# Attention and feed-forward in one kernel: loads at the stage boundary moved forward, and the sums for the softmax bound and the RMS norm queued later

### What does this kernel compute?

```python
# one core: x is [4096, 1024]; 16 heads of 64; d_ff 4096
qkv = (x @ w_qkv).reshape(4096, 3, 16, 64)
attn = softmax(causal(q @ k.T / 8))            # per head
x = layernorm(x + (attn @ v) @ w_out)
# the feed-forward, with ternary weights:
def ternary(w):
    return sign(w) * (abs(w) > 0.5 * mean(abs(w)))
def linear(x, w):
    return (x / (rms(x) + 1e-8)) @ ternary(w).T
x = layernorm(x + linear(gelu(linear(x, w_up)), w_down))
```

### What was edited?

Loads. `w_qkv` is loaded in three parts (k, q, v) and each chunk of `xT` in two halves; the first k part and the first half come first in the queue. In stage two `w_out` lies on chunks 0 and 1 of `xT`, half of the up weights on chunks 2 and 3, the down weights on chunks 4 to 7; each is loaded when the last pair's product of that chunk is done (`free_xT`). The other half of the up weights lies on the slot of pair 4 in `kt` and `vs`, and is loaded when that pair's attention is done.

Order of attention. Chunk 0 of stage two's three pairs runs ahead of the last chunk of pair 4, inside stage one. Units are no longer emptied at the end of a pair or of a half chunk (`drain`), and the queue grows by one ahead of the first unit of a chunk; `up` empties it after its first group.

Bound. The product with `blk` for k and for q is put on PE six pieces of work after its squares. The product with `o64` is replaced by two DMAs that swap the halves of a column between the two heads' partitions and one addition on POOL, six pieces later again.

RMS norm. `sums` of a half chunk comes after three pieces of the down product, not ahead of it. The side work's share per unit goes from 0.24 to 0.27.

```diff
-    load_w(0)
-    load_x(0)
-    load_w(1)
+    load_w(0, 1)
+    load_x(0, 0)
+    load_x(0, 1)
+    load_w(0, 0, 2)
+    load_w(1, 1, 0, 2)
     for c in range(1, NCH):
-        load_x(c)
+        for half in range(2):
+            load_x(c, half)
...
         sk = G.done()
+        work.defer(6, lambda: norm(p, c, 0, sk))
         yield 2 * MM512
-        while bounds:
-            bounds.popleft()()
-            yield 60.0
...
+        work.defer(6, lambda: norm(p, c, 1, sq))
...
+    def norm(p, c, which, sq):
...
+        T.put("matmul", bank[:], blk[:], sqb[:, which], start=True, stop=True)
+        tq = nrm_free[which] = T.done()
+        V.after(tq, nrm_read.get(i))
+        V.put("reduce_max", nrm[:, i, which:which + 1], bank[:], axis=AX.X)
...
+        V.put("tensor_mul", nrm[:, i, 2:3], nrm[:, i, 1:2],
+              kmx[:, col:col + 1])
+        both = V.done()
+        Y.after(both)
+        swapped = [Y.dma(rings["sw"], nrm[64:128, i, 3:4], nrm[0:64, i, 2:3]),
+                   Y.dma(rings["sw"], nrm[0:64, i, 3:4], nrm[64:128, i, 2:3])]
+        work.defer(6, lambda: bound(p, c, i, swapped))
+
+    def bound(p, c, i, swapped):
...
+        G.after(*swapped, ctok)
+        G.put("tensor_tensor", nrm[:, i, 2:3], nrm[:, i, 2:3], nrm[:, i, 3:4],
+              ALU.add)
...
+    def free_xT(c, tq):
+
+        if c < 2:
+            G.after(tq)
+            wo_tok[c] = G.dma(
...
+        while next(side, 0) is None:
+            pass
+        t, q = (0, c - 2) if c < 4 else (1, c - 4)
+        Y.after(tq, *[w8_tok[32 * t + 8 * q + i] for i in range(8)])
+        w8l_tok[t, q] = Y.dma(
...
+    def drain(lag):
+        while pend and len(pend) > lag + (pend[0][3] == 0):
+            emit_pv()
...
+            if p == G1 - 1 and c == NCH - 1:
+                while (7, 1) not in qs_tok:
+                    work.step()
+                load_q(1)
+                load_att(0)
+                units = att_units(range(G1, NP), 0) + units
+            elif p == G1 - 1 and c == NCH - 2:
+                while (7, 0) not in b_tok:
+                    work.step()
+                load_q(0)
...
-                    side_pull(0.24 * wide)
-                if len(pend) > LAG:
-                    emit_pv()
-        if p < G1 - 1:
-            while pend:
-                emit_pv()
+                    side_pull(0.27 * wide)
+                drain(LAG)
...
-    for s in range(19):
+    for s in range(2, 19):
...
-            gens += [sums(prev), woven(down(2 * prev), 3, *trans)]
+            gens.append(woven(down(2 * prev), 3, sums(prev), *trans))
...
-                if len(pend) > LAG:
-                    emit_pv()
+                drain(LAG)
...
-            while pend:
-                emit_pv()
```

More of the change, by code:

```diff
@@ L34 @@
 W_ORDER = [0, 1, 2, 5, 3, 6, 4, 7]
-WO_SLOT = 2
+UP_SLOT = 2
 MM512, MM256, MM128 = 216.0, 112.0, 58.0
-QKV_NS = 18 * MM512 + 32 * MM128 + 120.0
+QKV_NS = 16 * MM512 + 32 * MM128
 class Lane:
@@ L188, in build_program @@
     xt_h = nc.dram_tensor("xt", [NCH, 128, 8 * 512], F32, kind="ExternalInput")
-    wqkv_h = nc.dram_tensor("w_qkv", [NP, 128, 8 * 384], F32,
+    wqkv_h = nc.dram_tensor("w_qkv", [NP, 3, 128, 1024], F32,
                             kind="ExternalInput")
@@ L208, in build_program @@
     blk_h = nc.inline_tensor(blk_np.astype(bf), "blk")
-    o64_h = nc.inline_tensor(np.full((128, 128), 1.0 / 64.0, np.float32)
-                             .astype(bf), "o64")
     onef_h = nc.inline_tensor(np.ones((128, 128), np.float32), "onef")
@@ L223, in build_program @@
     blk = sb(ctx, "blk_s", [128, 128], BF16)
-    o64 = sb(ctx, "o64_s", [128, 128], BF16)
     onef = sb(ctx, "onef_s", [128, 128], F32)
@@ L234, in build_program @@
     nrm = sb(ctx, "nrm", [128, 4, 4], F32)
-    nrb = sb(ctx, "nrb", [128, 4, 2], BF16)
     kmx = sb(ctx, "kmx", [128, 64], F32)
@@ L251, in build_program @@
     qt = sb(one, "qt", [128, 2, S], BF16)
-    wq = sb(one, "wq", [128, 2, 8, 384], BF16)
+    wq = sb(one, "wq", [128, 2, 3, 8, 128], BF16)
+    wr = sb(one, "wr", [128, 3, 1024], F32)
+    wneg = sb(one, "wneg", [128, 1024], BF16)
+    wter = sb(one, "wter", [128, 2, 1024], FP8)
     qst = sb(one, "qst", [128, 2, 512], BF16)
@@ L255, in build_program @@
     ast = sb(one, "ast", [128, 2, 4, 128], BF16)
-    wr = sb(one, "wr", [128, 3, 1024], F32)
-    wneg = sb(one, "wneg", [128, 1024], BF16)
-    wter = sb(one, "wter", [128, 2, 1024], FP8)
     one.close()
     two = ExitStack()
-    wup8 = sb(two, "wup8", [128, NFB, 8, 128], FP8)
+    wo = sb(two, "wo", [128, 8, D], BF16)
+    wupa = sb(two, "wupa", [128, 16, 8, 128], FP8)
     wdn8 = sb(two, "wdn8", [128, NFB, 1024], FP8)
@@ L271, in build_program, with wup_block @@
     hsq = sb(two, "hsq", [128, 512], F32)
+    kt8 = kt.bitcast(FP8)
+    vs8 = vs.bitcast(FP8)
+    def wup_block(fb, ch):
+        if fb < 16:
+            return wupa[:, fb, ch, :]
+        if fb < 24:
+            return bass.AP(kt8, 2 * UP_SLOT * S + 1024 * (fb - 16) + 128 * ch,
+                           [[8 * S, 128], [1, 128]])
+        return bass.AP(vs8, 2 * UP_SLOT * NT * 130 + 1024 * (fb - 24)
+                       + 128 * ch, [[8 * NT * 130, 128], [1, 128]])
     sc = [ctx.enter_context(nc.psum_tensor(f"sc{i}", [128, 2, 512], F32))
@@ L282, in build_program @@
     rings = {n: Ring(n, k) for n, k in dict(
[L283 to L293, removed]
+        c=1, x=16, wq=6, qst=2, ast=2, wr=3, wter=2, sw=8, qs=2, att=1, wo=2,
+        w8=8, xr=4, out=4).items()}
+    for dst, src in ((idn, idn_h), (tri, tri_h), (blk, blk_h),
                      (onef, onef_h), (pw, pw_h)):
@@ L297, in build_program, with load_w @@
     w_tok, x_tok, w_last = {}, {}, {}
-    def load_w(n):
+    def load_w(n, *parts):
         p = W_ORDER[n]
@@ L302, in load_w, with load_x @@
             G.after(w_last[W_ORDER[n - 2]])
[L303 to L308, removed]
-    load_w(0)
-    load_x(0)
-    load_w(1)
+        for part in parts:
+            w_tok[p, part] = G.dma(
+                rings["wq"], wq[:, n % 2, part],
+                wqkv_h[p, part].rearrange("p (c n) -> p c n", n=128))
+    def load_x(c, half):
+        x_tok[c, half] = G.dma(
+            rings["x"], xT[:, c, 4 * half:4 * half + 4],
+            xt_h[c, :, 2048 * half:2048 * half + 2048]
+            .rearrange("p (c n) -> p c n", n=512))
+    load_w(0, 1)
[3 more added lines that the diff above has]
+    load_w(1, 1, 0, 2)
     for c in range(1, NCH):
-        load_x(c)
+        for half in range(2):
+            load_x(c, half)
     V.put("memset", bass.AP(vs, 64, [[4 * NT * 130, 128], [65, 4 * NT * 2]]),
@@ L336, in qkv, with gemm @@
         busy = kv_free.get(slot)
-        def gemm(col):
+        def gemm(part):
             k, bank = banks.take()
-            T.after(w_tok[p], x_tok[c], banks.free[k])
+            T.after(w_tok[p, part], banks.free[k])
             for ch in range(8):
-                T.put("matmul", bank[:], w[:, ch, col:col + 128],
-                      xT[:, c, ch, :], start=(ch == 0), stop=(ch == 7))
+                T.after(x_tok[c, ch // 4])
+                T.put("matmul", bank[:], w[:, part, ch, :], xT[:, c, ch, :],
+                      start=(ch == 0), stop=(ch == 7))
                 if ch % 2 and ch < 7:
@@ L348, in qkv @@
         gemm_out = []
-        yield from gemm(128)
+        yield from gemm(1)
         k, bank, tq = gemm_out.pop()
@@ L379, in qkv @@
             qsq_done[i] = sq
+        work.defer(6, lambda: norm(p, c, 1, sq))
         yield 2 * MM512
         k, bank = banks.take()
-        T.after(banks.free[k])
+        T.after(w_tok[p, 2], banks.free[k])
         for t4 in range(4):
@@ L387, in qkv @@
                       xT[:, c, ch, 128 * t4:128 * t4 + 128],
-                      w[:, ch, 256:384], start=(ch == 0), stop=(ch == 7))
+                      w[:, 2, ch, :], start=(ch == 0), stop=(ch == 7))
             if t4 < 3:
@@ L394, in qkv @@
             if n + 2 < NP:
-                load_w(n + 2)
+                load_w(n + 2, 1, 0, 2)
         v_tok[p, c] = evict(
@@ L402, in qkv @@
         yield 8 * MM128
[L405 to L434, removed]
+        if p == W_ORDER[-1]:
+            free_xT(c, tq)
@@ L436, in bound @@
+    def norm(p, c, which, sq):
+        i = (W_ORDER.index(p) * NCH + c) % 4
+        if W_ORDER.index(p) < 2:
+            i = 2 * (c % 2) + W_ORDER.index(p)
         col = p * NCH + c
         k, bank = banks.take()
[L438 to L445, removed]
@@ L446, in bound @@
-        G.after(tb, ctok)
+        T.after(sq, banks.free[k], ctok)
+        T.put("matmul", bank[:], blk[:], sqb[:, which], start=True, stop=True)
+        tq = nrm_free[which] = T.done()
+        V.after(tq, nrm_read.get(i))
+        V.put("reduce_max", nrm[:, i, which:which + 1], bank[:], axis=AX.X)
+        tok = V.done()
+        banks.give(k, tok)
+        V.after(tok)
+        if which == 0:
+            if c == 0:
```

(95 more changed lines are left out.)

### Where does the old version spend its time?

How to read it: one execution, slowest core, us unless ns; L and a number is a source line. 1 busy time by engine, 2 the same in 40 slices (tenths; PEclk the granted TensorE clock), 3 DMA queues, 4 the chain that set the end, 5 groups by cost and what they waited for, 6 DMA issues and landing times.

```text
span 2461.2 us, 54344 instructions; the slowest of 8 cores (2450.4 to 2461.2 us)
## 1 busy us (share of the span) xinstructions
PE 2202.9 (90%) x21162; PEld 1369.2 (56%) x21314; DVE 1235.5 (50%) x2084; ACT 1372.9 (56%) x1436; POOL 332.6 (14%) x550
## 2 busy tenths in 40 slices
PE   5889899888788889589999999999999999999998
PEld 2555455455455455366566646656656646556555
DVE  2454555567667653256455545634534534444544
ACT  1578788778677678432334444455465565655001
POOL 2222121112222212000100010010010010000110
PEclk8999999999999999689999999999999999999999
DMA  9034333435344310801000101000000000100000
GB/s 157 17 104 129 95 111 112 117 98 141 110 126 127 107 61 15 243 9 42 29 35 25 46 18 35 35 32 32 26 27 31 32 19 19 46 18 18 35 18 18
DMA packets 75514, 154.70 MB, mean 63 GB/s; under 512 B 27008, under 2 KB 47616, under 8 KB 73216
## 3 DMA queue, kind: packets, MB, share of 16 engines
q1 hardware_dynamic: 70880, 134.44, 17.1%
q0 software_dynamic: 4384, 16.78, 4.2%
HBM read 134.42 MB, written 33.55 MB: 68 GB/s over the span
## 4 chain that ended last, share of the span: by engine, by line
PE 76%; DVE 8%; issue 6%; ACT 6%; DMA 2%; POOL 1%; DVEq 0%; SPq 0%; ACTq 0%; POOLq 0%
PE mm L76 56%; PE sc L76 11%; PE pv L76 9%; ACT pb L76 4%; DVE nrm L76 1%; DVE kt L76 1%; DMA pw_s<-pw 1%; DMA qs<-q_s 1%; DVE vs L76 1%; ACT L76 1%; DVE yb L76 1%; ACT hT L76 1%; POOL st L76 1%; DVE ast L76 1%; DVE pb L76 1%
## 5 line engine op out<-in xcount | busy, mean ns | idle before, releaser
L76 ACT ACTIVATE pb<-sc,bias 128x1024 bf16<-128x1024 f32 (+3 forms) x1152 | 1185.7, 1043 | 606.4 <-PE sc L76 573.2
L76 PEld LDWEIGHTS pv<-vs,pb 128*128 128x128 bf16 x8448 | 396.0, 98 | 268.8 <-issue 91.2
L76 PE MATMUL mm<-wdn,hT 128*128 128x512 fp8e4 x2048 | 522.6, 394 | 7.2 <-DVE xnT L76 7.2
L76 PE MATMUL pv<-vs,pb 128*128 128x65 bf16 x8448 | 449.3, 195 | 63.2 <-DVE ast L76 23.1
L76 PE MATMUL mm<-xnT,wup 128*128 128x256 bf16 x4096 | 452.6, 273 | 5.2 <-ACT hT L76 5.2
L76 PEld LDWEIGHTS mm<-xnT,wup 128*128 128x128 fp8e4 x4096 | 399.1, 98 | 55.2 <-issue 8.7
L76 PE MATMUL mm<-xT,wq 128*128 128x512 bf16 x965 | 291.3, 396 | 78.2 <-DVE nrm L76 46.9
L76 ACT ACTIVATE hT<-mm 128x512 bf16<-128x512 f32 x256 | 151.3, 597 | 362.9 <-PE mm L76 362.7
L76 PEld LDWEIGHTS mm<-wdn,hT 128*128 128x128 bf16 x2048 | 181.7, 101 | 242.2 <-issue 86.6
L76 PE MATMUL sc<-qt,kt 64*128 64x512 bf16 (+3 forms) x1440 | 271.4, 373 | 8.2 <-ACT pb L76 8.0
L76 DVE TENSOR_TENSOR pb<-pb,tri_s 128x256 bf16<-128x256 bf16 x256 | 80.5, 319 | 245.8 <-ACT pb L76 245.2
(11 more groups left out here) (61 smaller groups left out, 1366.6 us busy)
## 6 DMA issues: line engine op xcount, KB each, us to landing
wr<-w_up SPq DMA_DIRECT2D x64, 512.0 KB, 3.8
wr<-w_down SPq DMA_DIRECT2D x64, 512.0 KB, 3.8
yb<-x SPq DMA_DIRECT2D x32, 512.0 KB, 3.3
out<-yb SPq DMA_DIRECT2D x32, 512.0 KB, 2.6
xT<-xt POOLq DMA_DIRECT2D x8, 1024.0 KB, 41.4
wq<-w_qkv POOLq DMA_DIRECT2D x8, 768.0 KB, 9.3
att_s<-ast SPq DMA_DIRECT2D x40, 128.0 KB, 2.3
atto<-att_s SPq DMA_DIRECT2D x8, 640.0 KB, 4.2
```

What stands on the lines that cost most here:

```text
L76: ins = ops[op](*args, **kw)
```

### How long did it take before?

| what | value |
|---|---|
| time, median of 3 runs | 2462.92 us (2462.12 to 2466.88) |
| the profiled execution's own time | 2462.7 us |
| its span on the slowest core (2 of 0 to 7) | 2461.2 us |
| spans of all cores | 2450.4 to 2461.2 us |
| mean granted TensorE clock, core by core | 0.968 to 0.974 |
| busy: PE, PEld | 2202.9 us (90%), 1369.2 us (56%) |
| busy: ACT, DVE, POOL | 1372.9 us (56%), 1235.5 us (50%), 332.6 us (14%) |
| chain that ended last, by engine | PE 76%, DVE 8%, issue 6%, ACT 6%, DMA 2% |

### What was expected?

TensorE was taken to bound both stages, so time comes only from PE's waits: 32 at the boundary, 40, 22 and 4 us, summed as 98, 2462.9 - 98 = 2365. Predicted 2368 us, range 2332 to 2418 us.

### What happened to the run time?

Faster: a run takes 5.8% less time than it did.

The change takes the kernel to 0.9419 of its time (95% interval 0.9394 to 0.9444): 2319.0 and 2323.8 us beside a median of 2464.7 us, or 143 us less. (Two more executions, at 2422.7 and 2468.2 us, had a lower granted clock on the cores of one die alone, and are left out.) The profiled execution took 2323.8 us; its span on the slowest core, 4, is 2322.2 us.

The account below looks back on a forecast made before the run.

Parts of the forecast that it names:

- the terms up to the first up product: Stage one and the boundary: 40 of 70 us from waits for `nrm` and `ast`, 4 from the first x, about 32 at the boundary.
- separating the two norm products: Stage one: waits for `nrm`, 46.9 us, mostly vanish when the products are queued later; with `ast`, 40 of 70 us counted.
- shorter waits behind an epilogue: Stage one: waits for `ast`, 23.1 us, of a new chunk's first product mostly vanish; with `nrm`, 40 of 70 us counted.
- an earlier start: Start of stage one: 4 us counted of the 18.2 us wait for the first x.
- The first x: Kernel start: 4 of 18.2 us counted, as q, v and the second pair's weights now come behind it.
- the other side: Swap DMAs queue behind bulk loads, holding PE 2 us in each of 64 bounds; with a merely shifted boundary wait, about 2490 us.
- The boundary: 1000 to 1040 us: loading weights piecewise beforehand and moving this attention into stage one, where it fills PE, gains about 32 us.
- the wait for the sums: Stage two: wait for `acc`, 2.2 us in each of 16 half chunks; 22 of 35.8 us counted, as the gelu wait stays.
- no longer emptying the queue of v products: Emptying the queue less often may give a few us more, set against the forced draining of side work.
- the forced finish of the side work: Forced draining of side work: a cost set against the few us from emptying the queue less often.

### Why was the prediction right or wrong?

Main cause: the kernel ran 143 us shorter, 0.9419 of its time, because PE's waits in three places went, and the largest share, 64 us, came from stage two. Of it, 45 to 51 us hang on one line, the place of the product that sums the squares for the RMS norm: with that line put back alone the kernel took 2375.0 us, 55 us more than the change, and moved alone in the kernel before it gave 2416.0 us, 47 us less. Where it stood, PE waited 2.2 to 2.5 us for a gelu and DVE's last two operations in each of 16 half chunks, and behind 12 of these waits it ran for some us at a granted clock of 0.50; at one of the two costliest, eight products of the down projection took 3.57 us in place of 1.89.

The prediction gave 2368 us (2332 to 2418) for about 2320 measured: 95 us of gain where there were 143. The direction and the places were right, and the terms up to the first up product were right in their sum: 76 us counted, 72.7 us shown by the traces. How these 72.7 us divide is less sure, and that the two parts below come so near to what was counted is partly luck.

- Stage one, with its start. The prediction took 44 us from separating the two norm products, shorter waits behind an epilogue, and an earlier start; the traces show 43.6 us up to the last q, k, v product, although the change has twelve more attention units ahead of it. With these units put back behind it, it ended at 931.9 us, 56.9 us earlier than in the kernel before. With the norm products put together again, and the filler's pace kept, the kernel took 2345.4 us, so 23 to 26 us are theirs. The rest, where the queue is no longer emptied at the end of a pair and the loads are split, was not taken apart.
- The first x. Here 4 us were counted as gained. The first matmul does start at 12.2 us in place of 18.2, but in the first 62 us PE is busy for 29.0 us against 33.6: a loss. This is the mechanism that the prediction named for the other side, the swap DMAs behind the bulk loads; the long waits that it gave PE, 11.2 and 5.9 us, both stand in the first 60 us (the last section has the rows of the first). The 2490 us given for it does not follow from its terms: 128 us for 64 bounds, with 66 us of gain left beside a boundary that gains nothing, make 2525 us.
- The boundary. The prediction called it the largest single loss and counted 32 us; between the last q, k, v product and the first up product the traces show 77.3 and 48.2 us, 29.1 us less, but part of that is the attention that now runs ahead of this product. With the boundary put back PE stood for 41.1 us for the reload of q, and the kernel was 40 us slower; there the loads were issued 15 us later behind the last q, k, v product than in the kernel before, and had `w_out` among them. If the boundary had stayed as long as in the kernel before, 77.3 us, behind that earlier end of the last q, k, v product, the loss would have been 16 us, an estimate. So no run gives the boundary's own worth, but with 47 to 55 us the line of the sums was the larger loss.
- Stage two, the step that failed: "I count 22 of 35.8 us" for the wait for the sums, and nothing for emptying the queue. As a count of waits the 22 us was fair: moved alone, the sums saved 28.2 us of time without a matmul, as the gelu's wait took some back. Two terms were missing. The same move took 16.7 us off PE's busy time, since the half clock behind most of the waits went with it. And no longer emptying the queue of v products at each half chunk is worth 13 to 19 us more (with the emptying put back, stage two took 1316.6 against 1297.4 us; 10.8 us of the difference are named waits). That had been set against the forced finish of the side work, which cost nothing that shows: in the changed kernel the last ternary weights were stored at 764 us, and the first load that needs them was issued at 868 us.

The lower clock stood in the rows that the prediction was made from: 0.65 and 0.50 at the boundary, where it was priced. For the waits of 2.2 us nothing was counted for it. The average over stage two, 0.98, looks harmless, but over 1362 us, 2% is 27 us, and by the busy times 22 us of it were there to gain. The Trainium skill says of this clock (TensorE: Matmul & The Clock Gate, Part 1): "the default state is throttled, and activity releases the throttle." The traces agree so far as they go: the clock fell to 0.50 behind 12 of the 16 waits of 2.2 to 2.5 us, each followed by eight products of one column, and behind none of the 23 waits for the gelu that are left, 0.8 us at most. They do not show what decides: behind 4 of the 16, and behind a wait of 2.08 us elsewhere, it stayed at 1.00.

### What carries over to other kernels?

A short wait of TensorE that comes back at a fixed place can cost more than its length: look at the clock and at the duration of the same matmul just behind it, at each return and not at one, and count both. A small product that depends on the tail of another engine's chain belongs a few pieces into the next large product, not ahead of it; that one line was worth 47 us. And when an experiment adds pieces to a filler that is spread by its estimated cost, the estimate has to follow, or the run measures the pace and not the edit.

### What did the runs show of the hardware that had not been expected?

Two waits of one length need not cost the same clock. A wait of 2.08 us for `atto` left it at 1.00 in the kernel before; with the sums' line alone moved, the same wait of 2.08 us was followed by 0.50, and the eight v products behind it took 0.60 us in place of 0.41.

A transfer of a few bytes can take three times as long beside bulk loads. The two swap DMAs of a bound move 256 bytes each and land in a median of 2.3 us between 100 and 900 us, but in 6.9 us between 15 and 75 us; over the first 62 us the DMA engines are 0.98 busy with x and the weights. The timeline of the changed kernel there, several engines:

```profile
26.44 34.52 SPq L76 DMA_DIRECT2D nrm<-nrm  x6
...
35.45 0.19 POOL L76 TENSOR_TENSOR nrm<-nrm 128x1 f32<-128x1 f32 x1 [6.82 <-DMA nrm<-nrm]
...
38.08 1.11 ACT L76 ACTIVATE pb<-sc,bias 128x1024 bf16<-128x1024 f32 x1
39.37 0.29 DVE L76 TENSOR_TENSOR pb<-pb,tri_s 128x256 bf16<-128x256 bf16 x1 [11.98 <-ACT pb L76]
39.58 0.68 DVE L76 CAST qt<-mm 128x512 bf16<-128x512 f32 x1
...
40.41 0.59 PE L76 MATMUL mm<-sqb,blk_s 128*128 128x512 bf16 x1 [11.21 <-DVE qt L76]
```

The bound is issued at 26.4 us and read by POOL at 35.5; ACT's first exponential waits for it, DVE's mask multiply for ACT, the eviction of `qt` stands behind the mask in DVE's list, and PE waits 11.2 us for the bank that it frees. The Trainium skill gives a DMA that GpSimd issues a fixed cost of about 2.0 us whatever its size (DMA: Bandwidth & Descriptors, Anatomy of one DMA). The swaps are issued by SyncE, so the figure is not given for them; their 2.3 us between 100 and 900 us is near it. The 6.9 us goes with full DMA engines; no run tried the swaps without the loads.
